# Row minima moved between stages, an earlier shift, and half of the last chunk's mask sums on VectorE

## What was changed

Stage two's last group takes the minima of pairs 12 and 13 of chunks 0 and 1 in place of pairs 2 to 4 of chunk 2. Those go into chunk 1, which hands pair 0 of chunk 3 to chunk 2. After stage two, two pairs are left for chunk 0 (four before) and two for chunk 1 (four before). The three spreads of chunk 0's time stand at earlier attend tiles, and the lifts and searches of VectorE around them are ordered anew. In the last chunk VectorE itself adds the mask of every second pair, from a pen that SyncE loads; GpSimd issues no mask DMA for those. The steps of stage two's layernorm and projections move up by a few tiles, and the order in which SyncE loads pens is worked out by a function.

```diff
-        3: tuple(t for t in range(TILES) if t % 5 in (2, 4)),
+        3: tuple(t for t in range(TILES) if t % 4 == 3 or t % 8 == 2),
...
-        7: chunk_tasks(1, (10, 11)) + chunk_tasks(2, (2, 3, 4)),
+        7: chunk_tasks(1, (10, 11)) + chunk_tasks(0, (12, 13)) + chunk_tasks(1, (12, 13)),
...
-    FIRST_TASKS = chunk_tasks(0, range(12, 16))
-    NEXT_TASKS = chunk_tasks(1, range(12, 16))
-    LATE_TASKS = {1: chunk_tasks(2, range(5, 16)) + chunk_tasks(3, (0,)), 2: chunk_tasks(3, range(1, 16))}
+    FIRST_TASKS = chunk_tasks(0, (14, 15))
+    NEXT_TASKS = chunk_tasks(1, (14, 15))
+    THIRD = 2
+    LATE_TASKS = {1: chunk_tasks(2, range(THIRD, 16)), 2: chunk_tasks(3, range(0, 16))}
...
-        7: (6, 7, 8, 11, 14, 15, 16, 19, 22, 23),
+        7: (6, 7, 8, 11, 21, 22, 23, 24, 26, 27, 30, 31),
...
+    HAND_PAIRS = tuple(range(0, PAIRS, 2))
+    USES = TASKS + chunk_tasks(CHUNKS - 1, HAND_PAIRS)
...
+            n = load_many_pens(IN_NEXT - n)
             sp.wait_ge(x1_ready, GROUPS)
...
-            n = load_many_pens(IN_NEXT - n)
             n = load_many_pens(6)
             load_x1(1)
-            n = load_many_pens(6)
+            n = load_many_pens(len(LATE_TASKS[1]) - 6)
             write_rows(0)
             load_x1(2)
-            n = load_many_pens(3)
+            n = load_many_pens(4)
             write_rows(1)
...
-                    add_mask(c, j)
+                    if c < JOINED or j not in HAND_PAIRS:
+                        add_mask(c, j)
...
-                if k == 16:
-                    turn_rows(g)
-                if k == 19:
-                    project_src(g)
-                if k == 23:
+                if k == 14:
+                    turn_rows(g)
+                if k == 16:
+                    project_src(g)
+                if k == 18:
                     project_values(g)
...
-                        if t == 12:
+                        if t == 11:
                             pe.wait_ge(values_ready, GROUPS)
                             pe.wait_ge(dst_ready, GROUPS)
                             turn_nearest(0, 1)
-                        if t == 13:
+                        if t == 12:
                             spread_least(1)
-                        if t == 27:
+                        if t == 25:
                             pe.wait_ge(shift_made, 2)
                             turn_nearest(1, 2)
-                        if t == 28:
+                        if t == 27:
                             spread_least(2)
...
-            LATE_STEPS = {1: (7, 8, 10, 11, 13, 14, 16, 17, 19, 21, 22, 24),
-                          2: (0, 1, 3, 4, 6, 7, 9, 10, 12, 13, 15, 16, 18, 19, 21)}
+            LATE_STEPS = {1: (7, 8, 9, 11, 12, 13, 15, 16, 17, 19, 20, 21, 23, 24),
+                          2: (0, 1, 3, 4, 6, 7, 9, 10, 12, 13, 15, 16, 18, 19, 21, 22)}
+
+            def add_pen(t):
+                n = len(TASKS) + HAND_PAIRS.index(t // 2)
+                dve.wait_ge(pens_in[pen_place(n)], 16 * use_of_place(n))
+                dve.wait_ge(lifted_vector, lifts_by("vector", JOINED, t))
+                nc.vector.tensor_tensor(score_tile(t), score_tile(t), pen_places[pen_place(n)][:, t % 2, :], ALU.add)\
+                    .then_inc(hand_masked, 1)
```

More of the change, by code:

```diff
@@ L105, in build @@
         5: tuple(range(8, 28, 2)),
-        6: tuple(range(0, 24, 2)) + (27, 28, 29, 30),
-        7: (6, 7, 8, 11, 14, 15, 16, 19, 22, 23),
+        6: tuple(range(0, 32, 2)),
+        7: (6, 7, 8, 11, 21, 22, 23, 24, 26, 27, 30, 31),
     }
@@ L117, in pen_place @@
             return 7
-        if n < IN_FIRST:
+        if n < IN_NEXT:
             return (0, 1, 4)[n % 3]
-        if n < IN_NEXT:
-            return (0, 1, 5, 6)[n % 4]
         return (2, 3, 0, 1, 5, 6)[(n - IN_NEXT) % 6]
@@ L130, in user_before, with folded_at, pens_wanted @@
         return max((e for e in range(n) if pen_place(e) == pen_place(n)), default=None)
+    def folded_at(n):
+        for g in range(2, GROUPS):
+            if n < len(BACK_TASKS[g]):
+                return g, FOLD_STEPS[g][2 * n + 1]
+            n -= len(BACK_TASKS[g])
+        return GROUPS, 0
+    def pens_wanted(n, g, s):
+        while n < IN_FIRST - 1:
+            c, j = TASKS[n]
+            free = user_before(n) is None or folded_at(user_before(n)) <= (g, KP * (s + 1) - 2)
+            if not free or (2 * c + 1) * SLOTS + j // (KP // 2) >= g * SLOTS + s or folded_at(n)[0] > g + 1:
+                break
+            n += 1
+        return n
     def lifts_by(engine, c, t):
@@ L326, in build @@
         lifted_pool = sem("lifted_pool")
+        hand_masked = sem("hand_masked")
         mask_added = [sem(f"mask_added{j}") for j in range(PAIRS)]
@@ L369, in load_pens @@
             def load_pens(n):
-                c, j = TASKS[n]
+                c, j = USES[n]
                 batch = (2 * c + 1) * SLOTS + j // (KP // 2)
                 sp.wait_ge(mask_out[batch % MASKS], (batch // MASKS + 1) * 32)
-                if user_before(n) is not None:
-                    sp.wait_ge(nearest_taken, 2 * (user_before(n) + 1))
+                before = user_before(n)
+                if before is not None and before >= len(TASKS):
+                    sp.wait_ge(hand_masked, 2 * (before - len(TASKS) + 1))
+                elif before is not None:
+                    sp.wait_ge(nearest_taken, 2 * (before + 1))
                 elif pen_place(n) in (2, 3, 4):
@@ L391, in _ @@
             load_x(0)
[L393 to L401, removed]
             n = 0
@@ L407, in _ @@
                         write_mask(g, s)
-                    for _ in range(PENS_LOADED.get(g, (0,) * SLOTS)[s]):
+                    while n < pens_wanted(n, g, s):
                         load_pens(n)
@@ L453, in _ @@
             load_x1(4)
+            n = load_many_pens(3)
             write_rows(3)
             load_x1(5)
+            n = load_many_pens(len(USES) - n)
             for i in range(4, GROUPS):
@@ L528, in _ @@
                     close_mask(g, k)
-                    if k == 11 and g > 0:
+                    if k == 9 and g > 0:
                         invert(g - 1)
@@ L865, in finish @@
                     copy_sum(g)
-                if k == 11:
+                if k == 10:
                     centre(g)
-                if k == 13:
+                if k == 12:
                     scale_rows(g)
+                if k == 15:
+                    copy_x1T(g)
                 if k == 17:
-                    copy_x1T(g)
-                if k == 20:
                     keep_src(g)
-                if k == 25:
+                if k == 19:
                     keep_values(g)
@@ L887, in exponent @@
             def exponent(c, t):
-                act.wait_ge(mask_added[t // 2], 16 * (c + 1))
+                if c == JOINED and t // 2 in HAND_PAIRS:
+                    act.wait_ge(hand_masked, 2 * HAND_PAIRS.index(t // 2) + t % 2 + 1)
+                else:
+                    act.wait_ge(mask_added[t // 2], 16 * (c + 1))
                 nc.scalar.activation(score_tile(t), score_tile(t), ACT.Exp, bias=bias_dst[:, t:t + 1], scale=-SCALE)\
@@ L950, in _ @@
                             act.wait_ge(masks_pool, N // 2 // P * GROUPS)
-                            act.wait_ge(nearest_taken, 2 * IN_FIRST)
+                            act.wait_ge(nearest_taken, 2 * IN_NEXT)
                             for b in range(2):
@@ L1142, in take_nearest @@
                     dve.wait_ge(sumT_ready, GROUPS + 2)
-                opens, closes = i == 0 and (c, j) in ((2, 5), (3, 0)), i == 1 and j == PAIRS - 1
+                opens, closes = i == 0 and (c, j) in ((2, THIRD), (3, 0)), i == 1 and j == PAIRS - 1
                 pen, here = pen_places[pen_place(n)][:, i, :], minus_dst[:, 2 * j + i:2 * j + i + 1]
@@ L1159, in take_nearest @@
                 taken.then_inc(nearest_taken, 1)
-            FINISH_STEPS = (6, 7, 8, 9)
+            FINISH_STEPS = (6, 7, 8, 8)
             LIFT_STEPS = (9, 10, 12, 13, 17, 18, 20, 21, 25, 26, 28, 29)
@@ L1178, in _ @@
                         keep_weights()
-                    if k in FINISH_STEPS:
+                    for _ in range(FINISH_STEPS.count(k)):
                         next(finish, None)
-                    if k == 26 and g > 0:
+                    if k == 20 and g > 0:
                         keep_dst(g - 1)
@@ L1229, in _ @@
                 lift(0, t)
-            for _ in range(2):
-                take_both(n)
-                n += 1
             for t in range(16, 20):
@@ L1235, in _ @@
             keep_dst(GROUPS - 1)
-            for _ in range(2):
+            for _ in FIRST_TASKS:
                 take_both(n)
                 n += 1
-            for t in range(20, EARLY):
+            for t in (20, 21):
                 lift(0, t)
-                if t in (21, 22):
-                    find_least(1, t - 21)
+            for b in range(2):
+                find_least(1, b)
+            for t in (22, 23):
```

(7 more changed lines are left out.)

## The program it belongs to

```python
def reference(x, adj, evals, t, W, a):                   # x 4096x128, adj 4096x4096, fp32
    coefs = exp(-evals * max(t[0], 1e-8))[:, None]
    x = layernorm(x + adj @ (coefs * (adj.T @ x)))       # stage one, then stage two
    Wh = x @ W                                            # graph attention
    e = leaky_relu((Wh @ a[:128])[:, None] + (Wh @ a[128:])[None, :], 0.2)
    e = where((adj > 0) | eye, e, -9e15)
    return layernorm(x + softmax(e, axis=1) @ Wh)
```

## The kernel as it stood

| what | before |
|---|---|
| median of 3 runs (lowest, highest) | 828.44 us (827.16, 829.63) |
| the profiled execution's own time, its span | 830.96 us, 829.2 us |
| TensorE busy | 754.2 us (91%) |
| VectorE busy | 667.0 us (80%) |
| ScalarE busy | 604.9 us (73%) |
| GpSimd busy | 401.6 us (48%) |
| DMA queue of the mask sums | 9216 packets, 67.11 MB, 29.7% of 16 engines' span |

### Its profile

The page is one execution under the profiler, slowest core; times in us unless marked ns, Lnnn a source line. Parts: engine busy times, 40 slices in busy tenths (PEclk is TensorE's granted clock), DMA queues, the critical chain, the costliest instruction groups (busy, mean ns, idle before and its releaser), DMA issues.

```text
span 829.2 us, 11105 instructions
## 1 busy us (share of the span) xinstructions
PE 754.2 (91%) x3374; PEld 521.3 (63%) x3374; DVE 667.0 (80%) x904; ACT 604.9 (73%) x900; POOL 401.6 (48%) x421
## 2 busy tenths in 40 slices
PE   4999999999999999999999999997478787689994
PEld 4788888888888888878787755443233432244441
DVE  5999999998765868698999799887779949999702
ACT  5788888877787878777777668785268874777674
POOL 1000000005564656578777779411595756589900
PEclk9999999999999999999999999999779999989997
DMA  8999999996888989889899939995599998899993
GB/s 330 417 414 416 416 416 417 416 410 238 264 300 284 325 259 335 270 309 329 289 352 300 303 100 271 280 255 139 143 288 297 297 302 250 222 267 287 287 285 91
DMA packets 100230, 246.07 MB, mean 297 GB/s; under 512 B 5810, under 2 KB 59220, under 8 KB 83796
## 3 DMA queue, kind: packets, MB, share of 16 engines
q1 hardware_dynamic: 90624, 178.28, 59.9%
q0 software_dynamic: 9216, 67.11, 29.7%
q10 hardware_dynamic: 340, 0.08, 0.0%
HBM read 174.15 MB, written 20.97 MB: 235 GB/s over the span
## 4 chain that ended last, share of the span: by engine, by line
PE 49%; DMA 12%; DVE 11%; POOL 11%; issue 11%; ACT 4%; SPq 1%; DVEq 0%; POOLq 0%; ACTq 0%
PE ps L563 21%; PE ps L605 12%; PE ps L701 7%; PE ps L732 5%; DMA late_rows<-mask_dram 5%; DMA mask_dram<-mask 3%; DMA pens<-mask_dram 3%; DVE nearest L1147 3%; POOL mask L492 3%; POOL turned L489 3%; DVE ps L1154 2%; POOL work L522 2%; POOL work L515 1%; DVE late_rows L1096 1%; DVE adjT_low L997 1%
## 5 line engine op out<-in xcount | busy, mean ns | idle before, releaser
L489 POOL TENSOR_SCALAR turned<-adjT_high 128x512 f32<-128x512 f32 x112 | 83.1, 742 | 267.0 <-ACT adjT_high L914 254.7
L997 DVE TENSOR_TENSOR adjT_low<-ps,adjT_high 128x512 fp32r<-128x512 f32 x224 | 149.1, 683 | 51.5 <-ACT adjT_high L914 50.9
L914 ACT ACTIVATE adjT_high<-ps 128x512 fp32r<-128x512 f32 x224 | 131.4, 597 | 55.0 <-PE ps L701 53.0
L997 DVE TENSOR_TENSOR split_low<-work,split_high 128x1024 fp32r<-128x1024 f32 x128 | 156.1, 1225 | 17.2 <-ACT split_high L800 6.3
L800 ACT ACTIVATE split_high<-work 128x1024 fp32r<-128x1024 f32 x128 | 135.4, 1062 | 34.5 <-PE ps L563 26.8
L701 PE MATMUL ps<-ident,work 128*128 128x128 f32 x1024 | 152.9, 272 | 0.0
L701 PEld LDWEIGHTS ps<-ident,work 128*128 128x128 f32 x1024 | 126.6, 140 | 41.7 <-issue 15.8
L732 PE MATMUL ps<-work,values 128*128 128x512 f32 x256 | 119.5, 615 | 27.7 <-ACT work L890 27.5
L732 PE MATMUL ps<-late_rows,values 128*128 128x512 f32 x256 | 116.4, 611 | 7.6 <-ACT late_rows L890 7.6
L492 POOL TENSOR_SCALAR mask<-turned 128x512 int8<-128x512 f32 x128 | 110.8, 866 | 10.6
L605 PE MATMUL ps<-adjT_high,split_high 128*128 128x512 f32 x224 | 107.1, 478 | 4.5 <-DVE adjT_low L997 4.4
(11 more groups left out here) (116 smaller groups left out, 1187.1 us busy)
## 6 DMA issues: line engine op xcount, KB each, us to landing
work<-in_adj SPq DMA_DIRECT2D x64, 1024.0 KB, 11.8
work<-in_adj SPq DMA_DIRECT2D x32, 2048.0 KB, 9.2
work<-mask_dram POOLq DMA_DIRECT2D x32, 1024.0 KB, 10.3
late_rows<-mask_dram POOLq DMA_DIRECT2D x32, 1024.0 KB, 10.3
mask_dram<-mask SPq DMA_DIRECT2D x64, 256.0 KB, 7.1
pens<-mask_dram SPq DMA_DIRECT2D x27, 256.0 KB, 4.0
turned_pens<-mask_dram SPq DMA_DIRECT2D x27, 256.0 KB, 3.9
nearest_pens<-mask_dram SPq DMA_DIRECT2D x10, 256.0 KB, 6.4
```

The lines of the kernel that those rows point to most:

```text
L489: nc.gpsimd.tensor_scalar(clipped, turned_part(g, k), TINY, 0.0, ALU.min, ALU.max)\
L914: nc.scalar.activation(part[:, k % 4, :], ps[:, k % 4, :], ACT.Copy)\
L997: return nc.vector.tensor_tensor(low, whole, high.bitcast(fp32), ALU.subtract)
```

## On the chip

The kernel now needs 4.8% more time.

The changed kernel takes 868.69 us (median of 3 runs, 865.85 to 870.97) against 828.44 us before: a ratio of 1.0484, 95% interval 1.0428 to 1.054. It is slower by some 40 us. Executions of one kernel differ, and some come out over 1.5% slower with no change to the kernel; all ratios here are taken without those.

A forecast was written before the change was run, and what follows sets the result against it. Bounds: VectorE's order at chunk 0's end, GpSimd's lifts and full DMA in chunks 1 and 2, TensorE in chunk 3. Terms 9 - 2 - 1 + 3 = 9 us gave 819 us, range 808 to 828 us.

The forecast's parts named there:

- The last chunk: In chunk 3 the DMA is relieved but TensorE is busy throughout: at most 2 to 4 us gained, 3 us counted.
- one more pair of minima in stage two's last group: Stage two's last group takes one pair more, 2.6 us of VectorE minima, of which 1 us was counted as lost.
- 2 us lost in chunks 1 and 2: Chunk 1 gets two more pairs of minima (5.2 us), chunk 2 one; VectorE waits for pens there, so 2 us lost.
- The spread that opens chunk 1: At chunk 0's end four minima (5.2 us) and tile 28's mask DMA (5.96 us) leave the path: 9 us gained.
- The named rival: Chunk 2's three further pairs, 7.7 us, delay its shift and slower GpSimd lifts: 832 us; slower by over 0.3% given 0.11.

## Review

### Why the prediction was wrong

It forecast 819 us, faster by 9 us; the kernel took 868.69 us, slower by 40 us. The main cause is VectorE's mask sums in the last chunk. With them taken out, and the last chunk's lifts shared out as before, the kernel took 840.92 us, and the stretch from the last chunk's spread (the step that opens its shift) to the end shrank from 119.4 to 91.0 us.

Term by term, TensorE's timeline gives 27.0 us lost in the last chunk where 3 us of gain were counted; 9.6 us lost in stage two's last group and chunk 0 where 1 was counted; 6.2 us lost in chunks 1 and 2 where 2 were; 7.0 us gained at the spread that opens chunk 1 where 9 were; and 4.2 us lost ahead of all this, for which there was no term. Together that is 40.0 us lost.

**The last chunk: wrong, and the failed step.** The prediction said that TensorE is busy throughout there, so that the relieved DMA gives at most 2 to 4 us, and counted a gain of 3 us. It took a stretch that TensorE bounds for one that could not get longer, and has no term at all for the 16 new sums on VectorE. By its busy time VectorE had room for them (in the kernel before it was busy for 16.36 of 20 us from 760 us on, and for 5.82 of 20 from 780 us on); by its order it had not.

- 18.8 us of the 28.4 us are order. At attend tile 12 TensorE needs the bank from which VectorE reads chunk 2's first rows, and that reading stands behind every lift of VectorE's in the last chunk, and now behind 16 sums as well. VectorE came to it 70 us after the chunk's spread instead of 33 us after it (819.77 - 749.84 against 770.12 - 736.80), and TensorE stood idle for 26.06 us. With that one reading moved to tile 14, and the layernorm's power that follows it moved up on GpSimd, the idle time was gone, the kernel took 851.46 us, and the last stretch 100.6 us.
- About 9 us are pace. With chunk 2's second rows read early too, the last stretch took 100.0 us, no less. VectorE's list of lifts and sums ran from 755.75 us to 819.8 us in the changed kernel; without the sums it took 24 us (753.79 to 777.70 us). The lifts took 1.27 us each, but the 16 sums took 38.5 us, 2.41 us each, where the shortest took 1.23 us. What this costs TensorE shows in the products for the last 16 tiles: 27.6 us without the sums, 36.1 us with both rows read early (793.81 to 829.90 us). For 5.7 us of that TensorE waited for exponentials, whose masks come by GpSimd's DMAs, which can start only behind VectorE's lifts (GpSimd waited 25.5 us for those). Behind the longest wait, 4.08 us, 24 passes took 12.10 us where 24 took 10.52 us earlier, with the granted clock at 0.50 of full speed (1.2 of 2.4 GHz) from 817.8 to 820 us: 1.6 us. Some 1 us is not accounted for.

**The way into the last chunk: two small terms were too small.** The prediction counted 1 us for one more pair of minima in stage two's last group. From the spread in that group to the next one, in chunk 0, 9.6 us were lost, and TensorE shows two waits there that the kernel before does not have. It waited 5.33 us for chunk 0's last minima: their two pens (masks that SyncE loads back) could be asked for only when buffers came free, behind the last mask store, at 529.69 us, and took 21.7 us to come, so VectorE waited 8.92 us. With these pens asked for earlier and no sums on VectorE, that wait was gone and the kernel took 833.04 us against 840.92 us by the medians, 3.7 us less by the profiled spans. And TensorE waited 3.99 us for the rows of stage two's last group: VectorE started their layernorm at 528.10 us, behind the late minima, where it had started at 520.18 us. That wait stayed with the pens asked for earlier, and was gone with the minima put back.

It counted 2 us lost in chunks 1 and 2. Chunk 1, from the spread that opens it to the one that opens chunk 2, lost 13.8 us: TensorE stood idle for 15.5 us at attend tile 16, against 2.7 us before, until VectorE had taken chunk 2's minima, three pairs more than before. Chunk 2 gave 7.6 us back; there VectorE's waits of 9.1 us for pens are gone. That makes 6.2 us in all. With the sums out and the minima put back, chunk 1's stretch was 72.1 us against 83.4 us, chunk 2's 82.3 us against 75.8 us, and the kernel took 829.51 us, level with before or just under it (ratio 0.988 to 0.9987).

**The spread that opens chunk 1: near in size, half right in its reason.** The prediction expected 9 us, about half from four minima taken out and half from a spread that no longer waits for tile 28. The stretch fell from 35.4 to 28.4 us, 7.0 us. It kept all of this, 28.5 us, with the minima back where they were: the earlier place of the spread makes it, not the minima taken out. In that run the total gained little from it, since 4.2 us were lost ahead of the first spread and 2.1 us in chunk 1.

**The named rival: right in its first half.** It said that three further pairs of chunk 2's minima, 7.7 us, come straight onto chunk 2's shift and onto GpSimd's slower lifts behind it, and end at 832 us. The first is in the trace, the wait of 15.5 us. The second is not: chunk 2 got 7.6 us faster. And it did not name what cost most, the last chunk.

**Still open:** the first spread came 4.2 us later. It stayed late with the minima put back (477.76 us against 473.57 us), so the moved layernorm steps or the new order of pens are left; neither was tried alone. The sums and the new sharing of the last chunk's lifts were taken out together, never apart.

### What to carry to other kernels

Before giving an engine more work because it has idle time, look at what else stands further down its fixed list, and which other engine needs it: 16 sums that fit into VectorE's spare time pushed a reading of 1.12 us back by 37 us, and TensorE stopped for 26 us. "This engine bounds the stretch" tells only that making the others faster gains nothing; it is no guarantee against making them slower. When loads are moved, ask when their buffers come free: a pen whose buffer is freed late is asked for late. Here it then met full DMA engines (share 1.04 from 530 to 552 us) and took 21.7 us to come.

### What the runs showed of the hardware

In these traces a VectorE sum with both inputs in SBUF stands still while GpSimd runs a tensor operation that reads SBUF. The two timelines of the changed kernel, first VectorE's, then GpSimd's (start us, us, engine, line, operation):

```profile
769.00 2.46 DVE L1117 SCALAR_TENSOR_TENSOR work<-slope_src,slope_dst,ps 128x1024 f32<-128x1024 f32 x2
771.56 5.68 DVE L1290 TENSOR_TENSOR work<-work,pens 128x1024 f32<-128x1024 f32 x1
777.17 1.27 DVE L1117 SCALAR_TENSOR_TENSOR work<-slope_src,slope_dst,ps 128x1024 f32<-128x1024 f32 x1
```

```profile
771.18 4.97 POOL L532 TENSOR_TENSOR work<-base_rows,work 128x1024 f32<-128x1024 f32 x2
```

GpSimd's two lifts end at 776.15 us, and the sum that started at 771.56 us ends at 777.24 us, 1.1 us after them; the sums that started while no lift ran took 1.23 us. VectorE's lift, which takes its shift from PSUM and so has one tensor in SBUF, took 1.27 us every time in this chunk. By the lower bound of 1.23 us, 16 sums would be 19.7 us of work; 38.5 - 19.7 = 18.8 us was standing still, which is an estimate (and a different quantity from the 18.8 us of order above). A run in which no lift meets a sum was not made. The Trainium skill says, in the page "SBUF — State Buffer", section "SBUF: two separate sides", that VectorE instructions with two SBUF inputs and GpSimd operations that read SBUF take a shared pair of ports by an exclusive lock, and that the loser blocks for the whole instruction. This trace agrees, with 5.68 us against 1.23 us, for a sum that waited out two lifts in a row.

A tiny operation can be caught in the same way: in the run without the sums the means' sign change on VectorE, four elements in each of 128 rows, took 10.19 us from 783.90 us, where such a one took 0.17 us at other times; it ended at 794.09 us, as the last of GpSimd's lifts in a row did (794.06 us). It cost nothing there, since TensorE had its next turn at 793.02 us without a wait.
